# A two-layer transformer on one core: the stack of head group 1 loaded in steps, expert biases on VectorE, inverse roots of the layer norms on GpSimd

## The chip, the core and the metric

The kernel runs on one core of one Trainium2 chip. The metric is the device time of one execution in microseconds (us); lower is better. Of the core's engines, TensorE multiplies matrices, VectorE, ScalarE and GpSimd work on elements, and SyncE issues DMA transfers. Each engine runs its own list of instructions in order; semaphores make one list wait for another.

## What is computed

`x` has 2048 tokens of 256 numbers in float32. Two layers, each with two residual steps:

```python
x = x + attn0(layernorm(x))      # 16 heads of 16, causal
x = x + ffn0(layernorm(x))       # top-8 of 32 experts, merged to 8 dominant ones, silu(gate)*up
x = x + attn1(layernorm(x))      # 16 heads of 16, causal, ALiBi: scores - slope_h * |i - j|
x = x + ffn1(layernorm(x))       # top-2 of 8 experts, gelu, plus a shared expert

def _layernorm(x, eps=1e-05):
    return (x - mean(x)) / sqrt(var(x) + eps)

def ffn1(xf):                    # gates [n, 8]: softmax over the two largest logits, else 0
    h = gelu(einsum('nd,edh->neh', xf, w1) + b1)
    out_e = einsum('neh,ehd->ned', h, w2) + b2
    routed = einsum('ne,ned->nd', gates, out_e)
    return routed + gelu(xf @ shared_w1 + shared_b1) @ shared_w2 + shared_b2
```

What the change is about: `b2` enters the result as the sum over experts of `gates[n, e] * b2[e, :]`.

## The kernel before

The tokens are four blocks of 512 (`NB`), each four tiles of 128 (`TPB`). The residual `xs` stays in SBUF, tokens on partitions. The 16 heads are four groups of four heads. Each layer goes through these stages:

- **Projection.** Per block: norm, transposes, then q, k and v. ScalarE, VectorE and GpSimd cut q and k into three bf16 parts (top, middle, low: lines 635, 640, 558), whose sum keeps float32's accuracy. SyncE stores the parts to DRAM (`store_parts`, line 463) and, as soon as a block's heads 0 to 7 are there, loads the operands of group 0 from it (`load_parts`, lines 466 to 472).
- **The operand stack.** `q_stack` and `k_stack` hold on their partitions 96 rows of parts (six pairings of a q part with a k part, 16 numbers each), three rows for a maximum, and in layer 1 twelve rows of positions for ALiBi. There are two of each, for even and odd groups. A load takes the parts to their six places: 12 DMAs of 16 rows.
- **Attention.** Two passes interleaved. Pass A multiplies scores (line 807), VectorE takes the maximum over each key row's columns (line 1086); at the end of a block the row of maxima is turned (line 788), GpSimd cuts it into three bf16 rows (`split_max`, lines 569 to 577) and issues three small DMAs that put them into `q_stack` (line 581). Pass B multiplies scores again with these rows in the operands (lines 823 and 827), so they arrive with the maximum subtracted, ScalarE raises e to them (line 673), TensorE multiplies by the values (line 839), VectorE divides (line 1103), GpSimd stores.
- **Experts.** Norm, transposes (line 741), logits and gates (`route0`, `route1`). Then per block a loop over the hidden tiles `m`: TensorE computes the hidden units (lines 913, 921) and spreads the gates over the partitions (`spread`, line 900), ScalarE applies silu or gelu, VectorE multiplies the two (line 1229). Then the down products (lines 933 and 935), two tiles of tokens at a time, which VectorE adds into `xs` (line 1125).

The order of the attention is worked out ahead by `schedule()` (lines 129 to 193), which puts steps of pass A (`A_STEPS`: max steps and one `row` step per block) between the units of pass B by a small cost model; `ROWS_NS = 8500` is its time from a row's last step to the row's landing. Each engine walks that list, or the part of it in `SIDE_ORDER` for SyncE, GpSimd and VectorE.

The places that the change touches:

- **SyncE.** After the projection's last store, `load_stack(l, 1)` (line 502) loads all four blocks of group 1 at once; in layer 1 with two DMAs of position rows ahead. The expert weights of the layer (`load_mix`) follow at the row of block 2 in the list. Groups 2 and 3 are loaded when the group two before has left its stack.
- **Norm.** `ln_statistics` (line 1016) makes mean and variance on VectorE, ScalarE takes the square root (line 615), `ln_rows` (line 1032) inverts it on VectorE (line 1035), refines it by four short operations and normalizes four tiles (line 1052). Norm 0 and 2 precede the attentions, 1 and 3 the experts. In the experts the norm of block b+1 stands on VectorE in front of the mixture of block b, and its two transposes on TensorE behind m = 0 and m = 2 (`TR_AFTER`).
- **b2 (layer 1).** The gates go to TensorE twice: as three bf16 parts for `spread` (copied to `gT`, line 1211) and in float32 (`gate_rows_exact`, line 889, copied at line 1214). With the float32 rows, one product per token tile opens the down sum (line 933).

Of the kernel before, what the change touches and what calls it, by code (L numbers as in the profile page):

```python
# [42 lines left out]
Q_PARTS = (0, 0, 0, 1, 1, 2)  # L43
K_PARTS = (0, 1, 2, 0, 1, 0)
# [55 lines left out]
STACK_DMAS = 12  # L100
# [131 lines left out]
TR_AFTER = (0, 2)  # L232
# [19 lines left out]
def two_layers(nc, x, attn_w0, attn_w1, columns, rows, gate_up0, down0, merge0, dominant0,  # L252
               w1, w2, b2, sw1, sw2, place_q, place_k, ones, expert_of_row, out):
    with ExitStack() as ctx:
# [41 lines left out]
        rstd = sb("rstd", [P, TPB])  # L296
        ident = sb("ident", [P, P])
# [9 lines left out]
        b2_s = sb("b2_s", [E1, D])  # L307
# [20 lines left out]
        gTf = work[0:E1, 7168:7168 + TB]  # L328
# [4 lines left out]
        q_parts = nc.dram_tensor("q_parts", [3, NG, NB, HD, G, TB], BF16, kind="Internal").ap()  # L333
        k_parts = nc.dram_tensor("k_parts", [3, NG, NB, HD, G, TB], BF16, kind="Internal").ap()
# [15 lines left out]
        ln_root = sems("ln_root", 4)  # L350
        ln_xn = sems("ln_xn", 4)
# [41 lines left out]
        down_mm = sems("down_mm", 2)  # L393
        x_out = sem("x_out")

        SMALL = 3
        MIX_DMAS = 3 * G0 + sum(I0 * g % P + I0 > P for g in range(G0))
        CONST_POOL = 9
# [3 lines left out]
        SIDE = (2 + M0, 3 + E1)  # L402
        GATE_ITEMS = (2, 3)
# [5 lines left out]
        def _(sp):  # L409
# [20 lines left out]
            def load_small():  # L430
                sp.dma_start(b2_s[:, :], b2).then_inc(small_in, 16)
# [25 lines left out]
            def store_parts(l, b, n):  # L457
# [4 lines left out]
                for g in range(2):  # L462
                    sp.dma_start(parts[:, 2 * m + g, b, :, :, :].rearrange("r d h t -> (d h) r t"),
                                 qk_p[64 * g:64 * g + 64, n, :, :]).then_inc(pj_out[l][n], 16)
# [23 lines left out]
            for l in range(2):  # L488
# [13 lines left out]
                load_stack(l, 1)  # L502
                for what, n in SIDE_ORDER:
# [13 lines left out]
                if l == 0:  # L517
                    sp.wait_ge(acc_mm[0], NT // 2)
                    for n in range(4):
                        load_attn(1, n)  # L520
            for b in range(NB):
# [7 lines left out]
        def _(pool):  # L529
# [10 lines left out]
            pool.tensor_copy(ident_bf[:, :], ident[:, :]).then_inc(const_pool, 1)  # L540
            pool.memset(v_all[:, :, :, HD:HD + 1], 1.0).then_inc(const_pool, 1)
# [10 lines left out]

# [833 lines left out]
```

## Time and profile before

| | |
|---|---|
| time, median of 3 runs | 1459.59 us (1454.97 to 1463.5) |
| profiled execution | 1459.7 us, span 1457.8 us |
| TensorE busy | 1363.5 us, 94% of the span |
| VectorE busy | 967.9 us, 66% |
| ScalarE busy | 685.1 us, 47% |
| GpSimd busy | 202.2 us, 14% |
| mean granted TensorE clock | 0.956 |

The span runs from the first to the last instruction of the profile; the time of the execution is a little more. PE is TensorE, PEld its weight load, DVE VectorE, ACT ScalarE, POOL GpSimd, SP SyncE; SPq is SyncE's issue of a DMA. A busy share is a mean over stages with different limits, so the times of the change's parts are looked for in the stretches where they stand. `work` and `area` are the program's names of whole SBUF regions in which several buffers lie (`area` here the rows of maxima, the outputs or a normalized block; `work` the parts of q and k or the hidden units).

### The profile page before, as it was taken

To read this page: it belongs to the slowest core of one execution; us is meant where nothing else is said; L and a number is where in the kernel's file an instruction comes from. 1 tells how busy PE (TensorE), PEld (TensorE's weight loads), DVE (VectorE), ACT (ScalarE), POOL (GpSimd) and SP (SyncE) were. 2 spreads that over 40 slices of the span, in tenths; PEclk is the share of its full clock that TensorE was granted. 3 is DMA by queue.
4 is the path that set the end of the run, shared out by engine and by line. 5 is a ranking of instruction groups with operands and counts; after the bars stand their busy time and mean duration, and the time that the engine had idled before them with its cause. 6 is when DMAs were issued, how large, how long until landed. Compare 5 with 4: busy or idle time off the path is not lost.

```text
span 1457.8 us, 20051 instructions
## 1 busy us (share of the span) xinstructions
PE 1363.5 (94%) x7816; PEld 615.4 (42%) x7816; DVE 967.9 (66%) x1985; ACT 685.1 (47%) x856; POOL 202.2 (14%) x345
## 2 busy tenths in 40 slices
PE   6869999999999998999997899999999999899998
PEld 3423334333333244656553333333333334375565
DVE  5668889888898515454358788988888861423321
ACT  3324465666666762223132355666666676313211
POOL 2311231211211100001032104112112110100000
PEclk9978999999999998999998899999999999899999
DMA  5582105205100000100147510450440000000000
GB/s 173 150 128 51 30 5 66 34 5 75 25 5 9 9 1 4 42 1 16 50 116 135 92 33 6 50 62 5 54 58 5 8 5 4 4 4 11 15 15 15
DMA packets 40345, 57.50 MB, mean 39 GB/s; under 512 B 12608, under 2 KB 31304, under 8 KB 40136
## 3 DMA queue, kind: packets, MB, share of 16 engines
q1 hardware_dynamic: 35642, 51.62, 19.8%
q0 software_dynamic: 4608, 4.60, 1.5%
q8 instruction: 62, 1.02, 0.3%
q14 instruction: 33, 0.27, 0.1%
HBM read 36.92 MB, written 14.68 MB: 35 GB/s over the span
## 4 chain that ended last, share of the span: by engine, by line
PE 83%; DVE 10%; DMA 3%; ACT 2%; issue 1%; POOL 1%; SPq 0%; DVEq 0%; ACTq 0%
PE psum L839 18%; PE psum L807 16%; PE psum L823 15%; PE psum L935 9%; PE psum L913 6%; DVE mx L1086 5%; PE psum L921 5%; PE psum L765 3%; PE psum L858 2%; DMA q_stack<-area 2%; PE psum L827 2%; PE psum L811 2%; PE psum L773 2%; PE psum L871 1%; PE psum L741 1%; DVE area L1103 1%
## 5 line engine op out<-in xcount | busy, mean ns | idle before, releaser
L1086 DVE TENSOR_REDUCE mx<-psum 128x1 f32<-128x512 f32 (+3 forms) x1120 | 679.8, 666 | 78.8 <-PE psum L811 40.5
L673 ACT ACTIVATE work<-psum 128x1024 f32<-128x1024 f32 (+3 forms) x640 | 541.8, 893 | 398.3 <-PE psum L823 259.5
L807 PE MATMUL psum<-k_stack,q_stack 108*128 108x512 bf16 (+7 forms) x1280 | 391.1, 361 | 13.3 <-DVE mx L1086 11.7
L823 PE MATMUL psum<-q_stack,k_stack 99*128 99x512 bf16 (+7 forms) x1280 | 348.7, 354 | 21.1 <-DMA q_stack<-area 19.5
L839 PE MATMUL psum<-work,v_all 128*17 128x512 f32 (+3 forms) x2560 | 297.2, 537 | 6.6 <-DVE area L1103 6.1
L807 PEld LDWEIGHTS psum<-k_stack,q_stack 96*128 96x128 bf16 (+1 forms) x1280 | 115.8, 99 | 295.9 <-DVE mx L1086 234.7
L823 PEld LDWEIGHTS psum<-q_stack,k_stack 99*128 99x128 bf16 (+1 forms) x1280 | 118.6, 99 | 166.8 <-ACT work L673 60.9
L935 PE MATMUL psum<-w_mix,work 128*128 128x256 f32 x512 | 125.8, 406 | 0.9 <-DVE work L1229 0.9
L1125 DVE TENSOR_TENSOR xs<-psum,xs 128x512 f32<-128x512 f32 x32 | 22.1, 691 | 136.6 <-PE psum L935 88.3
L935 PEld LDWEIGHTS psum<-w_mix,work 128*128 128x128 f32 x512 | 102.9, 204 | 22.0 <-issue 5.8
L811 PE MATMUL psum<-tri,ident_bf 128*128 128x128 bf16 x512 | 102.3, 226 | 0.0
L1229 DVE TENSOR_TENSOR work<-psum,work 128x512 f32<-128x512 f32 x56 | 38.7, 692 | 92.2 <-PE psum L900 91.9
L827 PE MATMUL psum<-ident_bf,tri 128*128 128x128 bf16 x512 | 99.1, 219 | 0.0
L913 PE MATMUL psum<-xT,w_mix 128*128 128x512 f32 x192 | 88.5, 607 | 1.2 <-DVE work L1220 1.2
L839 PEld LDWEIGHTS psum<-work,v_all 128*17 128x17 f32 x2560 | 42.5, 95 | 100.5 <-issue 57.9
L921 PE MATMUL psum<-xT,w_mix 128*128 128x512 f32 x160 | 81.8, 640 | 0.0
L569 POOL TENSOR_TENSOR area<-area,zeros 16x128 bf16<-16x128 f32 x32 | 14.2, 444 | 438.5 <-DVE area L1097 438.5
L558 POOL TENSOR_TENSOR work<-qk_r,work 128x512 bf16<-128x512 f32 x32 | 36.6, 1157 | 238.5 <-ACT work L640 238.5
L588 POOL DMA_DIRECT2D xT<-area x32 | 17.9, 559 | 359.0 <-DVE area L1114 358.8
L765 PE MATMUL psum<-xT,w_attn 128*128 128x512 f32 x128 | 62.8, 628 | 0.7 <-ACT xT L619 0.7
L811 PEld LDWEIGHTS psum<-tri,ident_bf 128*128 128x128 bf16 x512 | 51.9, 101 | 17.0 <-issue 4.8
L827 PEld LDWEIGHTS psum<-ident_bf,tri 128*128 128x128 bf16 x512 | 50.2, 98 | 10.5
(114 smaller groups left out, 867.4 us busy)
## 6 DMA issues: line engine op xcount, KB each, us to landing
q_stack<-q_parts SPq DMA_DIRECT2D x36, 256.0 KB, 16.0
k_stack<-k_parts SPq DMA_DIRECT2D x36, 256.0 KB, 18.0
q_parts<-work SPq DMA_DIRECT2D x32, 192.0 KB, 2.7
k_parts<-work SPq DMA_DIRECT2D x32, 192.0 KB, 2.7
xT<-area POOLq DMA_DIRECT2D x32, 128.0 KB, 2.5
q_stack<-q_parts SPq DMA_DIRECT2D x48, 64.0 KB, 2.8
k_stack<-k_parts SPq DMA_DIRECT2D x48, 64.0 KB, 2.8
xs<-x SPq DMA_DIRECT2D x4, 512.0 KB, 7.4
```

The lines of the kernel that those rows point to most:

```text
L673: act.activation(probs[:, (2 * k + hh) % 4, :, 0:w], psum[:, 2 * hh:2 * hh + 2, 0:w], ACT.Exp).then_inc(at_exp[l], 1)
L765: last = pe.matmul(psum[:, bank, :], w_attn[:, which, k, m * P:(m + 1) * P], xT[:, k, b * TB:(b + 1) * TB], start=(k == 0), stop=(k == KD ...
L807: last = pe.matmul(dst, q_stack[0:KA[l], par, i // TPB, h0 + h, i % TPB * P:(i % TPB + 1) * P], k_stack[0:KA[l], par, s0 // TB, h0 + h, s0 ...
L811: last = pe.matmul(dst[:, w - P:w], ident_bf[:, :], tri[:, :], start=False, stop=True)
L823: last = pe.matmul(psum[:, h, 0:w], k_stack[0:KB[l], grp % 2, j // TPB, h, j % TPB * P:(j % TPB + 1) * P], q_stack[0:KB[l], grp % 2, b, h, ...
L827: last = pe.matmul(psum[:, h, 0:P], tri[:, :], ident_bf[:, :], start=False, stop=True)
L839: last = pe.matmul(psum[32 * h:32 * h + HD + 1, O_BANK, TB - w:TB], v_all[:, j, G * grp + h, :], probs[:, (2 * k + h // 2) % 4, h % 2, 0:w ...
L913: last = pe.matmul(psum[:, HID_BANKS[2 * (n % 2) + s], :], w[:, k, m * P:(m + 1) * P], xb(k), start=(k == 0), stop=(k == KD - 1))
L921: last = pe.matmul(psum[:, HID_BANKS[n % 4], :], w, xb(k), start=(k == 0), stop=(k == KD - 1))
L935: last = pe.matmul(dst, hidden[:, m, c0:c0 + P], w[:, m, :], start=(m == 0 and l == 0), stop=(m == mm - 1))
L1086: V.tensor_reduce(mx[:, h0:h0 + nh, i, s0 // TB], slot[:, 0:nh * w].rearrange("p (h c) -> p h c", h=nh), AX.X, ALU.max).then_inc(a_max[l], 1)
L1229: V.tensor_tensor(hidden[:, m, :], psum[:, SIDE_BANK, :], src[:, q % 2, :], ALU.mult).then_inc(hid_done[l], 1)
```

## The change

- **Stack.** The parts in DRAM are laid out block first, with part and row number next to each other, and the slots of the parts in SBUF are ordered so that pieces of one load that lie on neighbouring rows go in one DMA: 6 DMAs of 48, 32 and 16 rows in place of 12 of 16. `load_stack(l, 1)` is replaced: blocks 0 and 1 of group 1 are loaded when the row of block 0 (of group 0) has landed, block 2 when the row of block 1 has, block 3 when that of block 2 has. The position rows of group 1 stay where they were. `load_mix` moves from block 2's place in the list to block 5's.
- **Roots.** GpSimd raises variance + eps to the power -1/2 (`ln_root_of`); ScalarE's square root and VectorE's reciprocal are gone.
- **Norm in the loop.** In the experts the statistics of block b+1's norm stand behind step m = 0 of block b's mixture, its rows behind m = 1 in layer 0 and m = 2 in layer 1 (`LN_AFTER`); the transposes behind m = 2 and 3, and m = 4 and 6 (`TR_AFTER`).
- **b2.** `gate_rows_exact`, its copy and the products at line 933 are gone. SyncE loads `b2`, broadcast to 128 partitions (1 MB), over the even `q_stack` after the attention of layer 1. VectorE adds gate times `b2` row into `xs`: 32 operations of 128x256 a block, two in each of the eight steps of the loop and 16 behind it.

```diff
+STACK_PARTS = ((0, 0, 3), (3, 1, 3), (5, 2, 3)), ((0, 0, 3), (3, 0, 2), (5, 0, 1))
+PART_SLOTS = (2, 1, 0), (0, 1, 2)
-STACK_DMAS = 12
+STACK_DMAS = 6
-TR_AFTER = (0, 2)
+TR_AFTER = ((2, 3), (4, 6))
+LN_AFTER = ((0, 1), (0, 2))
...
-        q_parts = nc.dram_tensor("q_parts", [3, NG, NB, HD, G, TB], BF16, kind="Internal").ap()
+        q_parts = nc.dram_tensor("q_parts", [NB, NG, 3, HD, G, TB], BF16, kind="Internal").ap()
...
-                for n in range(6):
-                    at = slice(HD * n, HD * n + HD)
-                    for stack, parts, r in ((q_stack, q_parts, Q_PARTS[n]), (k_stack, k_parts, K_PARTS[n])):
-                        sp.dma_start(stack[at, group % 2, b0:b1, :, :].rearrange("d b h t -> d b (h t)"),
-                                     parts[r, group, b0:b1].rearrange("b d h t -> d b (h t)")).then_inc(signal, 16)
+                for stack, parts, pieces in ((q_stack, q_parts, STACK_PARTS[0]), (k_stack, k_parts, STACK_PARTS[1])):
+                    for n, r0, r1 in pieces:
+                        at = slice(HD * n, HD * (n + r1 - r0))
+                        sp.dma_start(stack[at, group % 2, b0:b1, :, :].rearrange("r b h t -> r b (h t)"),
+                                     parts[b0:b1, group, r0:r1].rearrange("b r d h t -> (r d) b (h t)")).then_inc(signal, 16)
...
-                load_stack(l, 1)
+                if l == 1:
+                    load_places(1)
...
-                        if blk == 2:
-                            sp.wait_ge(a_split[l], 3)
+                        if blk < NB - 1:
+                            sp.wait_ge(a_row[l][blk % 2], 48 * (blk // 2 + 1))
+                            for b in ((0, 1), (2,), (3,))[blk]:
+                                load_parts(1, b, b + 1, at_stack[l][1])
+                        elif blk == NB + 1:
+                            sp.wait_ge(a_split[l], blk + 1)
...
+                    sp.wait_ge(at_yn[1], NBLK)
+                    sp.dma_start(b2_rows.rearrange("p e c -> p (e c)"), b2.broadcast_to([P, E1 * D])).then_inc(b2_in, 16)
...
+            def ln_root_of(n, b):
+                pool.wait_ge(ln_var[n], b + 1)
+                pool.tensor_tensor(rstd[:, :], lnt[:, 0, :], neg_half[:, :], ALU.pow).then_inc(ln_root[n], 1)
...
-                act.activation(lnt[:, 1, :], lnt[:, 0, :], ACT.Sqrt).then_inc(ln_root[n], 1)
...
-                    if l == 1:
-                        pe.matmul(dst, gTf[:, c0:c0 + P], b2_s[:, :], start=True, stop=False)
...
-                V.reciprocal(rstd[:, :], lnt[:, 1, :]).then_inc(ln_stat[n], 1)
...
+            def add_expert_bias(b, half, e):
+                if half == 0 and e == 0:
+                    dve.wait_ge(xb_done[2], b + 1)
+                    dve.wait_ge(b2_in, 16)
+                elif e:
+                    dve.wait_ge(b2_add, 2 * (E1 * (2 * b + half) + e))
+                for q in (2 * half, 2 * half + 1):
+                    row = xs[:, TPB * b + q, :]
+                    V.scalar_tensor_tensor(row, b2_rows[:, e, :], rt[:, 5, q, e:e + 1], row, ALU.mult, ALU.add).then_inc(b2_add, 1)
...
                     V.tensor_tensor(hidden[:, m, :], psum[:, SIDE_BANK, :], src[:, q % 2, :], ALU.mult).then_inc(hid_done[l], 1)
+                    if l == 1:
+                        add_expert_bias(b, 0, m)
+                    if b + 1 < NB and m == LN_AFTER[l][0]:
+                        ln_statistics(2 * l + 1, b + 1)
+                    if b + 1 < NB and m == LN_AFTER[l][1]:
+                        ln_rows(2 * l + 1, b + 1)
...
-                    if b + 1 < NB:
-                        layer_norm(2 * l + 1, b + 1)
                     mixture(l, b)
...
+                    if l == 1:
+                        rest_of_bias(b)
```

What follows is the order of instructions at two places. A row is the source line, the operation, result and operands, the shape, and the semaphores waited for. First SyncE in layer 0, from the projection's last store (`k_parts<-work`) to the first instruction of the expert weights' load (`dom`), before:

```order
L463 DMA k_parts<-work 64x3x512 [waits pj_parts0]
L463 DMA k_parts<-work 64x3x512
L471 DMA q_stack<-q_parts 16x4x2048 [waits pj_out0_3,pj_out0_2]
L471 DMA k_stack<-k_parts 16x4x2048
...
L471 DMA k_stack<-k_parts 16x4x2048
L440 TENSOR_LOAD dom [waits dom_in,a_split0]
```

and now, where `a_row0_0` and `a_row0_1` count the landed rows of maxima of even and odd blocks:

```order
L468 DMA k_parts<-work 64x3x512 [waits pj_parts0]
L468 DMA k_parts<-work 64x3x512
L476 DMA q_stack<-q_parts 48x2048 [waits a_row0_0,pj_out0_3,pj_out0_2]
L476 DMA q_stack<-q_parts 32x2048
L476 DMA q_stack<-q_parts 16x2048
L476 DMA k_stack<-k_parts 48x2048
...
L476 DMA q_stack<-q_parts 48x2048 [waits a_row0_1]
...
L476 DMA q_stack<-q_parts 48x2048 [waits a_row0_0]
...
L445 TENSOR_LOAD dom [waits dom_in,a_split0]
```

The twelve loads of four blocks each have become four times six loads of one block, with two waits between them.

Second, VectorE in the experts of layer 1, block 0, between the last operation of the gates (`gparts`) and the multiplications of the loop (L1229 before, L1248 now). Before:

```order
L1146 CAST gparts<-rt 128x4x8
L1024 BN_STATS stats<-xs 128x6 x4
L1028 BN_AGGR mv<-stats 128x2 x4
L1030 TENSOR_SCALAR lnt<-mv 128x4
L1035 RECIPROCAL rstd<-lnt 128x4
...
L1052 TENSOR_SCALAR xn<-xs,mv,lnt 128x256 x4
L1211 COPY gT<-psum 24x512
L1214 COPY work<-psum 8x512
L1229 TENSOR_TENSOR work<-psum,work 128x512 x8
```

Now:

```order
L1159 CAST gparts<-rt 128x4x8
L1233 COPY gT<-psum 24x512
L1248 TENSOR_TENSOR work<-psum,work 128x512
L1222 SCALAR_TENSOR_TENSOR xs<-q_stack,rt,xs 128x256 x2
L1039 BN_STATS stats<-xs 128x6 x4
...
L1248 TENSOR_TENSOR work<-psum,work 128x512
L1222 SCALAR_TENSOR_TENSOR xs<-q_stack,rt,xs 128x256 x2
L1248 TENSOR_TENSOR work<-psum,work 128x512
L1222 SCALAR_TENSOR_TENSOR xs<-q_stack,rt,xs 128x256 x2
...
L1065 TENSOR_SCALAR xn<-xs,mv,lnt 128x256 x4
L1248 TENSOR_TENSOR work<-psum,work 128x512
L1222 SCALAR_TENSOR_TENSOR xs<-q_stack,rt,xs 128x256 x2
```

The next block's norm has moved from in front of the gates' copy into the loop, in two halves, and two bias operations (`xs<-q_stack,rt,xs`; the `b2` rows lie where `q_stack` was) stand behind each multiplication.

## Rows read from the trace of the kernel before

**Rows 1.** The page: busy time per engine, and the chain that ended last.

```profile
PE 1363.5 (94%) x7816; PEld 615.4 (42%) x7816; DVE 967.9 (66%) x1985; ACT 685.1 (47%) x856; POOL 202.2 (14%) x345
...
PE 83%; DVE 10%; DMA 3%; ACT 2%; issue 1%; POOL 1%; SPq 0%; DVEq 0%; ACTq 0%
```

**Rows 2.** TensorE's longest waits: us in total, times, longest us.

```profile
PE psum L823 <- DMA q_stack<-area: 19.5, 2, 9.8
```

**Rows 3.** Timeline of SyncE, layer 0: start us, us, line, operation, out<-in.

```profile
33.72 1.24 SPq L463 DMA_DIRECT2D k_parts<-work  x2
...
84.25 0.33 SPq L471 DMA_DIRECT2D q_stack<-q_parts  x1
...
89.30 0.43 SPq L471 DMA_DIRECT2D k_stack<-k_parts  x1
```

**Rows 4.** Timeline of GpSimd, the row of block 1.

```profile
89.70 1.48 POOL L581 DMA_DIRECT2D q_stack<-area  x3 [0.29 <-POOL area L577]
```

**Rows 5.** Timeline of TensorE, both layers: in brackets idle before, and releaser.

```profile
105.77 1.03 PE L823 MATMUL psum<-q_stack,k_stack 99*128 99x512 bf16 x2 [9.81 <-DMA q_stack<-area]
...
805.78 1.03 PE L823 MATMUL psum<-q_stack,k_stack 111*128 111x512 bf16 x2 [9.72 <-DMA q_stack<-area]
```

**Rows 6.** Windows: stretch, busy us per engine, PEclk, DMA share, GB/s.

```profile
90.00:100.00 10.00, 5.75 (x17) 1.65 (x17) 7.09 (x12) 0.00 (x0) 1.19 (x3) 0.52 1.05 118
100.00:110.00 10.00, 4.23 (x22) 1.94 (x23) 1.39 (x2) 2.05 (x2) 0.00 (x0) 0.50 1.04 114
```

**Rows 7.** Timeline of TensorE in the expert parts.

```profile
549.69 1.11 PE L741 MATMUL psum<-ident,xn 128*128 128x128 f32 x4 [3.52 <-DVE xn L1052]
...
1246.19 0.66 PE L741 MATMUL psum<-ident,xn 128*128 128x128 f32 x4 [3.53 <-DVE xn L1052]
...
1262.46 0.60 PE L889 MATMUL psum<-ident,rt 128*8 128x128 f32 x4 [1.25 <-DVE gT L1211]
1263.84 0.38 PE L900 MATMUL psum<-gT,spread 24*128 24x512 bf16 x1 [0.77 <-DVE work L1214]
...
1315.55 0.60 PE L889 MATMUL psum<-ident,rt 128*8 128x128 f32 x4
1316.92 0.39 PE L900 MATMUL psum<-gT,spread 24*128 24x512 bf16 x1 [0.78 <-DVE work L1214]
...
1319.59 0.38 PE L900 MATMUL psum<-gT,spread 24*128 24x512 bf16 x1
...
1321.82 0.39 PE L900 MATMUL psum<-gT,spread 24*128 24x512 bf16 x1
...
1438.25 0.69 PE L933 MATMUL psum<-b_s,work 8*128 8x256 f32 x2
1438.87 4.58 PE L935 MATMUL psum<-w_mix,work 128*128 128x256 f32 x20
```

**Rows 8.** Timeline of ScalarE: projection of block 1, and the end of layer 1's attention.

```profile
37.14 0.69 ACT L635 ACTIVATE work<-psum,cols 128x512 bf16<-128x512 f32 x1 [1.79 <-DMA k_parts<-work]
...
1242.21 1.28 ACT L615 ACT_TABLE_LOAD   x1
```

**Rows 9.** Lines view: shapes, count | busy us, mean ns | idle before, releasers.

```profile
L1229 DVE TENSOR_TENSOR work<-psum,work 128x512 f32<-128x512 f32 x56 | 38.7, 692 | 92.2 <-PE psum L900 91.9
...
L558 POOL TENSOR_TENSOR work<-qk_r,work 128x512 bf16<-128x512 f32 x32 | 36.6, 1157 | 238.5 <-ACT work L640 238.5
...
L551 POOL TENSOR_TENSOR xs<-xs,brow 128x1024 f32<-128x1024 f32 x12 | 27.9, 2348 | 109.6 <-DVE xn L1052 58.8 <-DVE area L1052 50.7
...
L1068 DVE SCALAR_TENSOR_TENSOR qk_r<-psum,cols,work 128x512 f32<-128x512 f32 x32 | 23.9, 749 | 29.8 <-ACT work L635 22.4 <-POOL work L558 7.5
...
L1024 DVE BATCH_NORM_STATS2 stats<-xs 128x6 f32<-128x256 f32 x64 | 22.3, 411 | 4.4 <-DMA xs<-x 4.4
...
L1052 DVE TENSOR_SCALAR xn<-xs,mv,lnt 128x256 f32<-128x256 f32 x44 | 15.2, 407 | 0.4
```

**Rows 10.** Timeline of VectorE at the start: the first norm.

```profile
8.73 0.18 DVE L1035 RECIPROCAL rstd<-lnt 128x4 f32<-128x4 f32 x1 [2.46 <-ACT lnt L615]
```

More of the change, by code:

```diff
@@ L306, in two_layers @@
         brow = sb("brow", [P, 5, D])
-        b2_s = sb("b2_s", [E1, D])
+        b2_rows = q_stack[:, 0, 0:2, :, :].rearrange("p b h t -> p (b h t)").bitcast(F32).rearrange("p (e c) -> p e c", e=E1)
         dom = sb("dom", [1, G0], I32)
@@ L327, in two_layers @@
         gT = sb("gT", [3 * E0, TB], BF16)
-        gTf = work[0:E1, 7168:7168 + TB]
-        q_parts = nc.dram_tensor("q_parts", [3, NG, NB, HD, G, TB], BF16, kind="Internal").ap()
-        k_parts = nc.dram_tensor("k_parts", [3, NG, NB, HD, G, TB], BF16, kind="Internal").ap()
+        q_parts = nc.dram_tensor("q_parts", [NB, NG, 3, HD, G, TB], BF16, kind="Internal").ap()
+        k_parts = nc.dram_tensor("k_parts", [NB, NG, 3, HD, G, TB], BF16, kind="Internal").ap()
         x_in = sems("x_in", NB)
@@ L590, in _ @@
             for l in range(2):
+                if l == 0:
+                    ln_root_of(0, 0)
+                    ln_root_of(0, 1)
+                else:
+                    ln_root_of(1, 1)
+                    ln_root_of(1, 2)
+                    ln_root_of(2, 0)
+                    ln_root_of(1, 3)
+                    ln_root_of(2, 1)
                 for b in range(NB):
+                    if l == 1 and b in (1, 2):
+                        ln_root_of(2, b + 1)
                     low_parts(l, b)
+                    if l == 0 and b < 2:
+                        ln_root_of(0, b + 2)
                     for n in range(PJ_ITEMS):
@@ L634, in top_part @@
                     act.wait_ge(pj_out[l][n], 32 * b)
-                act.activation(qk_p[:, n, 0, :], psum[:, PJ_BANKS[n], :], ACT.Identity, bias=bcol[:, l, which, m:m + 1]).then_inc(pj_top[l], 1)
+                act.activation(qk_p[:, n, PART_SLOTS[which][0], :], psum[:, PJ_BANKS[n], :], ACT.Identity, bias=bcol[:, l, which, m:m + 1]).then_inc(pj_top[l], 1)
             def middle_part(l, b, n):
@@ L883, in gate_rows @@
                 last.then_inc(side_mm[l], 1)
-            def gate_rows_exact(b):
-                pe.wait_ge(side_free[1], GATE_ITEMS[1] * b + 2)
-                for q in range(TPB):
-                    last = pe.transpose(psum[0:E1, SIDE_BANK, q * P:(q + 1) * P], rt[:, 5, q, 0:E1], ident[:, :])
-                last.then_inc(side_mm[1], 1)
             def spread(l, b, m):
@@ L931, in down_pair @@
                     dst = psum[:, ACC_BANKS[pair % 2], q * D:(q + 1) * D]
-                    if l == 1:
-                        pe.matmul(dst, gTf[:, c0:c0 + P], b2_s[:, :], start=True, stop=False)
                     for m in range(mm):
-                        last = pe.matmul(dst, hidden[:, m, c0:c0 + P], w[:, m, :], start=(m == 0 and l == 0), stop=(m == mm - 1))
+                        last = pe.matmul(dst, hidden[:, m, c0:c0 + P], w[:, m, :], start=(m == 0), stop=(m == mm - 1))
                 last.then_inc(down_mm[l], 1)
@@ L990, in _ @@
                             hidden_mm(l, b, m + ahead)
-                        if b + 1 < NB and m in TR_AFTER:
-                            transpose_part(2 * l + 1, b + 1, TR_AFTER.index(m))
+                        if b + 1 < NB and m in TR_AFTER[l]:
+                            transpose_part(2 * l + 1, b + 1, TR_AFTER[l].index(m))
                     if b + 1 < NB:
@@ L1067, in project @@
                             dve.wait_ge(pj_parts[l], count - 1)
-                        V.scalar_tensor_tensor(qk_r[:, n % 2, :], bank, bcol[:, l, which, m:m + 1], qk_p[:, n, 0, :],
+                        V.scalar_tensor_tensor(qk_r[:, n % 2, :], bank, bcol[:, l, which, m:m + 1], qk_p[:, n, PART_SLOTS[which][0], :],
                                                ALU.add, ALU.subtract).then_inc(pj_free[l], 1)
@@ L1122, in add_acc @@
                     if l == 1:
-                        dve.wait_ge(xb_done[2], pair // 2 + 1)
+                        dve.wait_ge(b2_add, TPB * E1 * (pair // 2 + 1))
                 xv = xs[:, 2 * pair:2 * pair + 2, :]
@@ L1229, in mixture, with rest_of_bias @@
                     V.tensor_tensor(hidden[:, m, :], psum[:, SIDE_BANK, :], src[:, q % 2, :], ALU.mult).then_inc(hid_done[l], 1)
+                    if l == 1:
[4 more added lines that the diff above has]
+                        ln_rows(2 * l + 1, b + 1)
+            def rest_of_bias(b):
+                for e in range(E1):
+                    add_expert_bias(b, 1, e)
             def first_constants():
```

68 lines of the change are left out of this document (28 added, 40 removed).

## Prediction

> **What bounds the kernel now.** I read the page's shares first: TensorE is busy 94% of the 1457.8 us span and holds 83% of the chain that ended last [rows 1]. So only two kinds of edit pay: those that take an idle stretch of TensorE away, and those that take instructions off it. Second, the waits: two waits of TensorE at the scores (line 823) on the small DMA `q_stack<-area` are 19.5 us together, by far its longest [rows 2]. Third, the stretches around them and around the two expert parts, engine by engine. There the reader is to see who is late, and by how much.
>
> The first stall: from 84.25 us SyncE issues 12 loads of 256 KB, the whole stack of head group 1 [rows 3], 3.1 MB. At 89.70 GpSimd issues three row DMAs that block 1 of group 0 needs [rows 4]. They land behind the loads: TensorE ran dry at 105.77 - 9.81 = 95.96 and starts again at 105.77; in layer 1 the same, 9.72 us [rows 5]. In that stretch the DMA engines are full (share 1.05 and 1.04) and move 118 and 114 GB/s; the granted clock is 0.52 and 0.50, the lower level, 1.2 GHz [rows 6].
>
> **The change part by part**, against the profiled execution (1459.7 us, 1.9 us outside its span; the median is 1459.59, so the two are one).
>
> *Stack of group 1 in steps.* The loads go out block by block: blocks 0 and 1 after the row of block 0 has landed, block 2 after that of block 1, block 3 after that of block 2, each as 6 DMAs of 48, 32 and 16 rows where 12 of 16 rows stood. Half of the bytes (1.57 MB) now lie ahead of the row of block 1. At 118 GB/s that is 13.3 us. SyncE also gets there earlier, since each block of the projection has six issues where it had twelve, and twelve take 5.5 us (84.25 to 89.73) [rows 3]: 2.7 us less. So it starts near 84.25 - 2.7 = 81.5 and ends near 94.9, and the row, issued at 89.70, lands about when TensorE runs dry (95.96): gain 9.5 of 9.8. In layer 1 two place loads (0.43 MB, 3.7 us at that rate) go ahead of them, so the row is some 2 us late: gain 8 of 9.7. Together -17.5. The bounds: where nothing starts earlier and the row waits for the last byte and the place loads, 3.5 in each layer, -7; where nothing is left of either wait, -19.5. What is late next: the row of block 2 meets no load any more, and TensorE had no gap there. The expert weights of the layer move from block 2's row to that of block 5, hundreds of us before they are read. SyncE waits in order, and what is queued behind its waits (the later blocks of group 1, these weights) has that room.
>
> The same rows bear on a rule of the Trainium skill (SBUF — State Buffer, "Door 1: The DMA port swizzle"): bandwidth depends on how many of the 16 ports the partitions of a transfer reach, and 16 neighbouring partitions reach four. Four sixteenths of the page's 435 GB/s are 109, close to the 114 to 118 seen; pieces of 48 rows would reach eight ports and drain faster. By that rule (an estimate from the page) the layer 1 gap goes too and the sum is 2 us lower.
>
> *Layer norm ahead of the expert parts.* TensorE ends the attention, then waits 3.52 us in layer 0 and 3.53 in layer 1 for normalized rows [rows 7], because ScalarE can load the square root's table (1.28 us) only after its last exponential [rows 8]. Now GpSimd raises to the power -1/2 as soon as the variance is there, with exponentials still to come, and VectorE's rows are done while TensorE still works: -7.0. What ends the next wait is the copy of the transposes, as before.
>
> *Exact gate rows and b2 products off TensorE (layer 1).* In block 0 the transposes of line 889 and the waits around them are 1.25 + 0.60 + 0.77 = 2.6 us; in blocks 1 to 3 they take from 1315.55 to 1316.92, 1.37 each [rows 7]: -6.7. This counts on VectorE copying `gT` at once, which it does, since the norm of the next block no longer stands ahead of the mixture. The b2 products: 1438.25 to 1438.87 is 0.62 us for one of 16 token tiles [rows 7]: -9.9.
>
> *What VectorE gets for that.* 128 scalar_tensor_tensor of 128x256. The trace has none; 0.41 us is a 128x256 tensor_scalar in SBUF and 0.75 the same operation at twice the columns from PSUM [rows 9]. I take 0.40, near the first. A step of the expert loop is then 0.69 + 2 x 0.40 + about 0.1 = 1.6 us on VectorE beside 2.23 on TensorE (1319.59 to 1321.82) [rows 7]: hidden. The next block's norm is not wholly: four statistics and four normalizing operations of 0.41 each [rows 9] and eight short ones like the reciprocal's 0.18 [rows 10], some 4 us in two halves; slack is 0.6 a step, and I charge 1 us in each of three blocks, +3, with bounds 0 and +8. The 16 operations behind the mixture (6.5 us) lie beside four tiles of down products of 4.58 us [rows 7]. The b2 load (1 MB, 9 us at 118 GB/s) may start when the last output is divided and is wanted behind the first gate product; these stood near 1242 and 1264 [rows 7, 8], and with 6 us saved between them and some 3 for the last output 12 us are left; if late, it holds the second step only.
>
> Here a rule of the Trainium skill speaks against the change (SBUF — State Buffer, "SBUF: two separate sides"): a VectorE operation with two SBUF inputs and a GpSimd operation that reads SBUF lock each other out for a whole instruction. GpSimd's row add takes 2.35 us [rows 9] and falls beside a bias step once in each of three blocks; by the rule (an estimate from the page and that row) up to 2 us a block more. No row of before has such a pair.
>
> *The start.* VectorE waits 2.46 us for the first root (the weights' scaling and a table load stand ahead of it on ScalarE), then 0.18 for the reciprocal [rows 10]. The power operation isn't in the trace: from below almost nothing, from above the 1.16 us of GpSimd's 128x512 subtraction [rows 9]. I take 0.5 for 128x4, and get 2.64 - 0.5 - 0.2 = -1.9. ScalarE's 1.79 us wait for `k_parts<-work` [rows 8] is a store that SyncE issues behind twelve loads, at 33.72 [rows 3]; 2.7 us earlier, it is gone: -1.8. Together -3.7, bounds -1 and -4.5. The other norms wait for GpSimd as they did for ScalarE: nothing.
>
> Sum: -17.5 - 7.0 - 6.7 - 9.9 + 3.0 - 3.7 = -41.8; 1459.7 - 41.8 = 1418. I leave out the clock: at the lower level between 90 and 110 us and after each attention it may fall for a shorter time once TensorE waits less; up to 8 us more.
>
> **Rivals.** (1) The row still lands late, because half of the stack is yet ahead of it and a queue once filled is drained first; for: 16 us from issue to landing before; against: only half the bytes, issued earlier. Then -7 in place of -17.5: 1428. (2) VectorE becomes the bound of layer 1's expert loop: at 0.75 us a bias operation a step is 0.69 + 1.5 + 0.1 = 2.3 us, over TensorE's 2.23, and the norm's 4 us and the row add's 2.35 are all exposed: about 7 us in three blocks, +20 in place of +3 with the last steps' excess: 1436. Against: 0.41 for the nearest row. (3) Slower: the power on GpSimd is a long routine. Five norms wait for it with nothing beside them (four in layer 0's projection, one in layer 1's), six in the expert loops have some 3 us of cover, so a power of p us costs about 5p + 6(p - 3). That eats 42 us from p = 5.5 on; at 7 us the time is about 1474. For: no row shows the operation. Against: 512 subtractions a partition take 1.16 us there, and 4 powers would have to take five times that. (4) The change doesn't do what it says, in that the wait only moves to the next row: the schedule of steps is the same and the row of block 2 had none; 1435 if so.
>
> **How the numbers follow.** Forecast 1418: 0.67. Rival 1: 0.16. Rival 2: 0.07. Rival 4: 0.04. Rival 3: 0.06, of which 0.04 lies over the old time and 0.02 within 7 us of it. 0.5% (7 us) is about what a measurement of this kernel tells from no change. Faster 0.94, same 0.02, slower 0.04. Fast end: both waits gone (-2), the clock (-8), nothing lost in the loops (-3): 1405. Slow end: the row late as in rival 1 (+10.5), the loops +8 in place of +3, the start -1: 1437, which takes in rivals 2 and 4.
>
> **What would show it.** The wait of the scores on the row DMA: under 3 us each in place of 9.8 and 9.7; no square root table loads; TensorE's gap behind each attention under 0.5 us; lines of exact gate rows and b2 gone; power operations under 1 us; the bias operations near 0.4 us and the steps of layer 1's loop still 2.23 us apart, save two a block. Powers of several us, or steps at VectorE's pace, would prove it wrong.

## The result, and the profile after

The changed kernel takes 1405.81 us (median of 4 runs, 1405.72 to 1407.41) where the kernel before took 1460.45 beside it: ratio 0.9632, 95% interval 0.9602 to 0.9663. Run again later with three other kernels it took 1402.58 us (5 runs, 1399.88 to 1405.53), ratio 0.9612 (0.9591 to 0.9633). The forecast of 1418 was 12 us too high. The range (1405 to 1437) held the first median by less than 1 us and missed the second by 2.4.

The page of the changed kernel, busy time and chain, against [rows 1]:

```profile
PE 1338.7 (95%) x7768; PEld 602.9 (43%) x7768; DVE 1019.4 (73%) x2093; ACT 664.0 (47%) x826; POOL 218.8 (16%) x362
...
PE 84%; DVE 12%; issue 1%; ACT 1%; POOL 1%; DMA 1%; DVEq 0%; POOLq 0%
```

TensorE lost 24.8 us of busy time, VectorE gained 51.5, and the chain holds 1% of DMA where it held 3%. TensorE's waits in the changed kernel, against [rows 2] (the scores are line 846 now):

```profile
PE psum L830 <- DVE mx L1099: 13.4, 40, 2.5
PE psum L764 <- DVE xn L1065: 9.9, 1, 9.9
...
PE psum L846 <- ACT work L700: 1.3, 4, 0.3
```

The wait on the row's DMA, 19.5 us, is gone from the list; the 9.9 us are the first norm of the program. How it went, by the timelines of the changed kernel (engines mixed, by time), against [rows 3 to 5]:

```profile
85.03 1.35 SPq L476 DMA_DIRECT2D k_stack<-k_parts  x3
...
88.30 1.48 POOL L600 DMA_DIRECT2D q_stack<-area  x3 [0.29 <-POOL area L596]
...
90.89 1.23 SPq L476 DMA_DIRECT2D q_stack<-q_parts  x3
...
94.36 1.06 PE L846 MATMUL psum<-q_stack,k_stack 99*128 99x512 bf16 x2
...
774.72 1.48 POOL L600 DMA_DIRECT2D q_stack<-area  x3 [0.29 <-POOL area L596]
...
781.05 1.23 SPq L476 DMA_DIRECT2D q_stack<-q_parts  x3
781.08 1.03 PE L846 MATMUL psum<-q_stack,k_stack 111*128 111x512 bf16 x2
```

SyncE issues the last load of blocks 0 and 1 by 86.4. GpSimd issues the row of block 1 at 88.30, and SyncE, which waits for it to land, goes on at 90.89: 2.6 us where it took 16. TensorE comes to the scores at 94.36 and 781.08 without a wait (no bracket). In layer 1 that is a near thing: there the row takes 6.3 us, from 774.72 to 781.05, and TensorE arrives as it lands (so too in the second profile, at 778.46 and 778.49). The stretch before the scores of layer 0, in the windows view (PE, PEld, DVE, ACT, POOL, then clock, DMA share, GB/s), against [rows 6]:

```profile
84.00:88.00 4.00, 2.69 (x16) 0.65 (x8) 3.51 (x8) 0.34 (x2) 2.15 (x5) 1.00 1.00 236
```

With the DMA engines as full as before the loads move 236 GB/s, not 114 to 118; over the whole load, 1.57 MB from 80.42 to 89.5, it is 173. Now the expert parts, timelines of the changed kernel, against [rows 7]:

```profile
536.08 0.66 PE L764 MATMUL psum<-ident,xn 128*128 128x128 f32 x4 [0.69 <-ACT xT L651]
...
1218.40 0.66 PE L764 MATMUL psum<-ident,xn 128*128 128x128 f32 x4 [0.69 <-ACT xT L651]
...
1237.88 2.34 POOL L565 TENSOR_TENSOR xs<-xs,brow 128x1024 f32<-128x1024 f32 x1 [3.82 <-DVE xn L1065]
1238.31 2.59 DVE L1222 SCALAR_TENSOR_TENSOR xs<-q_stack,rt,xs 128x256 f32<-128x256 f32 x2
1238.46 0.38 PE L917 MATMUL psum<-gT,spread 24*128 24x512 bf16 x1 [0.30 <-DVE work L1248]
...
1241.56 0.38 PE L917 MATMUL psum<-gT,spread 24*128 24x512 bf16 x1 [0.37 <-DVE work L1248]
...
1382.48 17.53 PE L950 MATMUL psum<-w_mix,work 128*128 128x256 f32 x80 [0.85 <-DVE work L1248]
```

The waits of 3.5 us for the norm are gone; the 0.69 is a copy that stood there before too. In layer 1's loop VectorE is late twice in a block (0.30 and 0.37 us here). A pair of bias operations takes 2.59 us beside GpSimd's row add. The lines view of the changed kernel, for the new operations:

```profile
L570 POOL TENSOR_TENSOR rstd<-lnt,neg_half 128x4 f32<-128x4 f32 x16 | 16.3, 1017 | 305.0 <-DVE lnt L1045 305.0
...
L1222 DVE SCALAR_TENSOR_TENSOR xs<-q_stack,rt,xs 128x256 f32<-128x256 f32 x128 | 60.9, 519 | 1.0
```

A power takes 1.02 us. The mean of 519 ns for a bias operation is 0.48 for 125 of them and 2.19 for three, one in each of three blocks, all three beside a row add.

The rest is the clock. The granted clock over the span, in 40 slices, of the page before:

```profile
PEclk9978999999999998999998899999999999899999
```

and after:

```profile
PEclk9989899999999999999999999999999999999999
```

A slice is 36 us. The dips behind the two attentions (slices 16 and 35 before) and those at the start of layer 1's attention (22 and 23) no longer show; in the second profile of the changed kernel slice 23 dips again. The lower stretch that lay at 90.4 to 110.9 us is now at 88.5 to 98.7. Adding up the trace's stretches at the lower level, 1.2 GHz, and TensorE's busy time in them: 101.0 us before, 77.6 after (74.7 in the second profile). Half of that is lost to the clock: 50.5 and 38.8. Where it came back is below, in the part on the prediction.

### The profile page after: what moved, and what is told of

The parts are those of the page before. It is cut to its first block, busy times and chain, and to the rows that moved or that the text cites. A ratio compares the mean times of both kernels' runs of the same rounds, so it can differ in the third digit from the quotient of the medians.

```text
span 1404.1 us, 20003 instructions
## 1 busy us (share of the span) xinstructions
PE 1338.7 (95%) x7768; PEld 602.9 (43%) x7768; DVE 1019.4 (73%) x2093; ACT 664.0 (47%) x826; POOL 218.8 (16%) x362
## 4 chain that ended last, share of the span: by engine, by line
PE 84%; DVE 12%; issue 1%; ACT 1%; POOL 1%; DMA 1%; DVEq 0%; POOLq 0%
PE psum L862 19%; PE psum L830 17%; PE psum L846 16%; PE psum L950 9%; PE psum L930 6%; DVE mx L1099 6%; PE psum L938 3%; PE psum L788 3%; PE psum L881 2%; PE psum L850 2%; PE psum L796 2%; PE psum L834 2%; DVE area L1116 1%; PE psum L894 1%; DVE work L1248 1%
## 5 line engine op out<-in xcount | busy, mean ns | idle before, releaser
L950 PE MATMUL psum<-w_mix,work 128*128 128x256 f32 x512 | 122.2, 403 | 1.8 <-DVE work L1248 1.8
L862 PEld LDWEIGHTS psum<-work,v_all 128*17 128x17 f32 x2560 | 42.5, 95 | 100.6 <-issue 57.8
L1248 DVE TENSOR_TENSOR work<-psum,work 128x512 f32<-128x512 f32 x56 | 38.6, 690 | 49.6 <-PE psum L917 49.3
L570 POOL TENSOR_TENSOR rstd<-lnt,neg_half 128x4 f32<-128x4 f32 x16 | 16.3, 1017 | 305.0 <-DVE lnt L1045 305.0
L721 ACT ACTIVATE work<-psum,cols 128x512 f32<-128x512 f32 x32 | 22.0, 687 | 85.6 <-DVE work L1248 44.5
L1222 DVE SCALAR_TENSOR_TENSOR xs<-q_stack,rt,xs 128x256 f32<-128x256 f32 x128 | 60.9, 519 | 1.0
```

Source lines behind the costliest of these rows:

```text
L862: last = pe.matmul(psum[32 * h:32 * h + HD + 1, O_BANK, TB - w:TB], v_all[:, j, G * grp + h, :], probs[:, (2 * k + h // 2) % 4, h % 2, 0:w ...
L950: last = pe.matmul(dst, hidden[:, m, c0:c0 + P], w[:, m, :], start=(m == 0), stop=(m == mm - 1))
L1222: V.scalar_tensor_tensor(row, b2_rows[:, e, :], rt[:, 5, q, e:e + 1], row, ALU.mult, ALU.add).then_inc(b2_add, 1)
```

## The experiments

Times are medians. The three sets ran on different chips; `before` ran beside each (1460.3, 1459.4 and 1458.8).

### The stack alone

The kernel before, with the stack's edits and nothing else.

> The kernel before with the change's stack part alone: 6 DMAs of 48, 32 and 16 rows a load, group 1 loaded block by block behind the rows, expert weights at block 5's row; norms, roots and b2 as before. My accounting from the two traces: TensorE's two waits for the row of maxima (9.8 and 9.7 us) go, -19.5, and with them some 3 us that TensorE worked at the lower clock around them; the start keeps its root on ScalarE. So 1460 - 19.5 - 3 = about 1437, both waits under 1 us. Rival: the waits went by the other parts (earlier start, norm); then one of them stays and the time is 1445 or more.

```diff
-                load_stack(l, 1)
+                if l == 1:
+                    load_places(1)
...
+                            for b in ((0, 1), (2,), (3,))[blk]:
+                                load_parts(1, b, b + 1, at_stack[l][1])
```

1435.92 us (1435.51 to 1437.26), ratio 0.9836 (0.982 to 0.9853): 24.4 us of the 54.6, as expected, and no wait for the row is left. TensorE's idle time is 21.2 us shorter than before, what it loses to the clock 2.6 (47.9). ScalarE's wait for the store [rows 8] went too, in the timeline of this kernel:

```profile
35.16 0.68 ACT L640 ACTIVATE work<-psum,cols 128x512 bf16<-128x512 f32 x1
36.29 0.63 ACT L645 ACTIVATE work<-qk_r 128x512 bf16<-128x512 f32 x1 [0.45 <-DVE qk_r L1073]
```

The 1.79 us in front of line 640's third part are gone, but the next instruction waits 0.45 for VectorE, and TensorE's gap behind it fell by 1.15 only (3.03 to 1.88).

### Steps or pieces

Two edits lie in the stack: the order (in steps) and the pieces (48, 32 and 16 rows). The changed kernel with each undone, and both.

> The changed kernel, with all four blocks of group 1 loaded at once behind the projection again, but in the wide pieces (6 DMAs of 48, 32 and 16 rows). Theory A, the bytes ahead of the row decide and the pieces matter little: 3.1 MB at the 114 to 118 GB/s of before, the waits are back at 8 to 10 us each, 1405.8 + 19 + some 5 us of lower clock = 1425 to 1431. Theory B, the wide pieces drain faster (in the changed kernel 1.57 MB went out from 80.4 to 88.7 us, 190 GB/s): 3.1 MB are gone 16.5 us after some 81, so the row lands near 98 where TensorE runs dry near 94.5, 3 to 4 us each: 1412 to 1415.

```diff
-                if l == 1:
-                    load_places(1)
+                load_stack(l, 1)
```

> The changed kernel with group 1 in steps, but each load in 12 DMAs of 16 rows as before. Theory A (bytes ahead decide): half the bytes are ahead of the row, no wait in layer 0 and at most 1 in layer 1, 1406 to 1408. Theory B (the pieces' width decides): 1.57 MB at 118 GB/s are 13 us from some 82 on, SyncE's twelve issues a block (5.5 us) are back and store later; row of block 1 near 96 to 97 in layer 0 and 2 to 3 us later in layer 1: waits of 2 and 4 us, and ScalarE's 1.8 us wait for a store again: 1411 to 1416.

```diff
-                    for n, r0, r1 in pieces:
-                        at = slice(HD * n, HD * (n + r1 - r0))
+                    for n, r0, r1 in [(n + r - r0, r, r + 1) for n, r0, r1 in pieces for r in range(r0, r1)]:
+                        at = slice(HD * n, HD * n + HD)
```

> The changed kernel with the old loads altogether: group 1 at once, 12 DMAs of 16 rows. Both theories: the waits of before are back, 9 to 11 us each, and lower clock around them: 1405.8 + 20 + 3 to 6 = 1428 to 1432. If it stays under 1420, the waits went by something else in the change (the earlier start, the roots).

(Its edit is the two above together.) At once with wide pieces: 1417.79 us (1413.28 to 1424.11). In steps with 16 rows: 1401.19 (1399.32 to 1403.98). At once with 16 rows: 1418.84 (1414.63 to 1419.63). TensorE at the scores of both layers, in the timeline of the kernel that loads at once in wide pieces:

```profile
100.16 1.03 PE L841 MATMUL psum<-q_stack,k_stack 99*128 99x512 bf16 x2 [6.01 <-DMA q_stack<-area]
...
788.84 1.03 PE L841 MATMUL psum<-q_stack,k_stack 111*128 111x512 bf16 x2 [5.54 <-DMA q_stack<-area]
```

Its loads, in the windows view:

```profile
90.00:100.00 10.00, 4.15 (x8) 0.66 (x7) 5.28 (x9) 0.00 (x0) 0.00 (x0) 0.50 1.04 159
```

At once, 16 rows, the timeline:

```profile
102.47 1.03 PE L841 MATMUL psum<-q_stack,k_stack 99*128 99x512 bf16 x2 [8.62 <-DMA q_stack<-area]
...
793.12 1.03 PE L841 MATMUL psum<-q_stack,k_stack 111*128 111x512 bf16 x2 [7.37 <-DMA q_stack<-area]
```

and the windows view:

```profile
94.00:104.00 10.00, 1.53 (x7) 0.85 (x8) 0.98 (x2) 0.46 (x1) 0.00 (x0) 0.50 1.05 129
```

In steps, 16 rows, the timeline:

```profile
779.60 1.03 PE L846 MATMUL psum<-q_stack,k_stack 111*128 111x512 bf16 x2 [1.22 <-DMA q_stack<-area]
```

and the windows view:

```profile
84.00:88.00 4.00, 2.98 (x24) 1.07 (x22) 3.51 (x8) 0.66 (x2) 1.50 (x4) 1.00 0.43 112
88.00:92.00 4.00, 3.38 (x14) 1.37 (x14) 4.00 (x8) 0.00 (x0) 2.14 (x5) 0.68 0.58 140
```

The steps decide: with them the wait is 0 in layer 0 and at most 1.22 in layer 1, whatever the pieces; without them it is 6.01 and 5.54, or 8.62 and 7.37. Wide pieces alone take 2.6 and 1.8 us off the waits; in full engines they drain at 159 GB/s against 129. So neither theory held whole. At once with wide pieces lies between the two (6 us of waiting where A had 8 to 10 and B 3 to 4); in steps with 16 rows the waits of B (2 and 4 us) did not come, and the time is under the ranges of both.

In layer 0 the 16-row loads in steps don't fill the DMA engines (share 0.43 and 0.58): SyncE hands out one of 64 KB every 0.46 us, and a row issued among them lands within 3.5 us. In layer 1 the place loads go ahead, the engines are full (share 1.04 at 772 to 776 us), and the row lands 7.4 us after its issue; that is the wait of 1.22.

The old waits cost 13.0 us in time (1418.84 to 1405.81) with 16.0 us of waiting, and not 20 to 25 as I had expected. My sign for "something else took the waits", a time under 1420, was set wrong: the time is under it, and the waits are there. (They are 1.2 and 2.4 us shorter than before; which other part did that no run separates.) The profiled executions, 8.7 us apart, show why: TensorE idles 15.0 us longer, but is busy at the lower level for 67.9 us in place of 77.6, since much of the lower clock falls on time in which it waits anyway.

That 16 rows in steps came out 4.6 us under the changed kernel isn't shown to be due to the pieces. The two traces differ in the time at the lower clock (71.7 and 78.5 us); the changed kernel was run again for that (below) and took 1399.9 to 1405.5.

### b2 back on TensorE, and no bias operations

> The changed kernel with b2 as it was before: exact gate rows and the products that open the down sums on TensorE, no bias operations on VectorE. By my terms: gate rows 4 x 1.37 = 5.5, b2 products 9.9, less the gaps of 0.67, 0.69 and 0.70 us that the loops now have because VectorE is late, 2.1: +13.3, about 1419, give or take 3 for the clock. Rival: what TensorE gave up came back as waits for VectorE (bias operations before the down sums are added); then the difference is under 6: 1406 to 1411.

```diff
+                    if l == 1:
+                        pe.matmul(dst, gTf[:, c0:c0 + P], b2_s[:, :], start=True, stop=False)
...
-                    if l == 1:
-                        add_expert_bias(b, 0, m)
```

1418.47 us (1417.95 to 1420.67), +12.7: as expected. TensorE's idle time is the same (61.1 us against 61.3: the loops' gaps stand against the waits for the exact rows' copy), its busy time at the full clock's rate is 14.1 us longer. So, on balance, nothing of what TensorE gave up came back as a wait.

> The changed kernel without the 128 bias operations; it leaves b2 out of the result, the load of b2 stays. What remains is what they cost. By my terms the three gaps in the expert loops go, 2.1 us: 1403 to 1404, give or take 3 for the clock. Rival: they also hold the logits and the down sums; then 8 or more: under 1398.

```diff
-                    if l == 1:
-                        add_expert_bias(b, 0, m)
...
-                    if l == 1:
-                        rest_of_bias(b)
```

1401.20 us (1398.71 to 1402.79), -4.6 against the first runs of the changed kernel, -1.4 against the second. TensorE's waits for VectorE at `spread`, first in the changed kernel, then in this one:

```profile
PE psum L917 <- DVE work L1248: 5.5, 10, 0.9
...
PE psum L917 <- DVE work L1249: 3.4, 4, 0.9
```

The two gaps in each of three loops (together 0.67, 0.69 and 0.70) are gone, and in the experts of layer 1 nothing else; 2.1 us are what the bias operations cost, the rest is within what the clock moves between runs.

### The norm in front of the mixture, and the power twice

> The changed kernel with the next block's norm in front of the mixture again (in both layers), with its root on GpSimd. Theory: the copy of the gates to gT in block 0 waits for the norm and its power, some 1.3 + 1.0 us in layer 1 and as much in layer 0, the 2.1 us of gaps in layer 1's loop go: 1405 to 1410. Rival: in every block the norm and the power (5.3 us) stand ahead of the copy while TensorE has some 5.5 us of hidden units to do, and the gates come late each time: 1412 or more.

```diff
-                    if b + 1 < NB and m == LN_AFTER[l][0]:
-                        ln_statistics(2 * l + 1, b + 1)
...
                 for b in range(NB):
+                    if b + 1 < NB:
+                        layer_norm(2 * l + 1, b + 1)
                     mixture(l, b)
```

1408.14 us (1404.05 to 1410.89), inside the expectation. TensorE's waits for the copy of the gates, layer 1, blocks 0 to 2:

```profile
1233.85 0.60 PE L917 MATMUL psum<-gT,spread 24*128 24x512 bf16 x1 [2.79 <-DVE gT L1233]
...
1281.24 0.39 PE L917 MATMUL psum<-gT,spread 24*128 24x512 bf16 x1 [0.54 <-DVE gT L1233]
...
1326.25 0.39 PE L917 MATMUL psum<-gT,spread 24*128 24x512 bf16 x1 [0.54 <-DVE gT L1233]
```

Block 0 pays 2.8 us, two others 0.54, and the loop's gaps (2.1 us) go: 1.8 us for the norm's place in layer 1. In layer 0 TensorE's idle time ahead of the first gate product grew by 2.6. By the times of these runs it can't be told from no change.

> The changed kernel with each power operation run twice (the first into a spare buffer), so each root comes 1.02 us later. By my rival 3, five norms have nothing beside them and the loops hide 3 us: +5, 1410 to 1412. If all are hidden: 1405 to 1407. If all sixteen are on the path: 1421 or more.

```diff
+                pool.tensor_tensor(pow_more[:, :], lnt[:, 0, :], neg_half[:, :], ALU.pow)
                 pool.tensor_tensor(rstd[:, :], lnt[:, 0, :], neg_half[:, :], ALU.pow).then_inc(ln_root[n], 1)
```

1407.11 us (1405.7 to 1408.65): +1.3 against the first runs of the changed kernel, and not 5; against the second runs it is +4.5, so the times alone don't settle it. VectorE's first wait, in the timeline of this kernel:

```profile
8.67 0.16 DVE L1052 TENSOR_TENSOR lnt<-rstd 128x4 f32<-128x4 f32 x1 [2.21 <-POOL rstd L572]
```

is 1.0 us longer than the changed kernel's 1.21, but TensorE's idle time grew by 1.5 us in all, 1.1 of it there. So most of what I had called exposed is hidden. In layer 1 TensorE now waits 0.49 us for the row, which came just in time before.

### Three versions that go on from the change

The changed kernel again, and three versions, each built on the one before.

> The changed kernel once more, beside the next three. In steps with 16 rows it took 1401.2, with wide pieces 1405.8, and the stages of the two profiles differ by the clock alone (78.5 us at the lower level against 71.7). If that is all, this run shows the same spread: a median between 1401 and 1407. If the wide pieces themselves cost 4 us, the median stays at 1405 to 1407 with every run above 1404.

> The changed kernel, with the shared expert's bias added once to the eight rows of b2 (the gates of a token sum to 1) on GpSimd during the last attention, b2 loaded at the end of group 2, and the four row adds of GpSimd in the expert loops gone. If the bias operation of 2.19 us (0.48 elsewhere) is that long because GpSimd's row add runs beside it, all bias operations take 0.48 now and the second gap of each loop (0.37 us) goes: 1.1 us less than the run before it. Rival: the long operation has another cause (the first wait for b2 or the norm); then one of 2 us stays and the time with it.

```diff
+                            pool.tensor_tensor(b2_rows, b2_rows, brow[:, 4:5, :].broadcast_to([P, E1, D]), ALU.add).then_inc(b2_sum, 1)
...
-                        add_row(2, 4, b, ln_xn[3], TPB * (b + 1))
```

> The kernel before this one with the norm of block 3 ahead of both attentions cut in two: statistics where they were, rows behind the second product of block 2's projection, so that VectorE doesn't wait 1.13 us for the power. If TensorE's 2.5 us wait for the maxima there comes from that norm, it falls to about 1 in each layer: 2 to 3 us less. Rival: VectorE is the bound in that stretch and the wait moves to the next maxima: no change within 1 us.

```diff
             def project(l, b):
                 for n in range(PJ_ITEMS):
+                    if b == 2 and n == ROWS_AT:
+                        ln_rows(2 * l, NB - 1)
```

> The kernel before this one with the norm's rows in layer 1's loop behind m = 4 in place of m = 2, and its transposes behind 6 and 7. VectorE has 2.23 - 0.69 - 0.79 = 0.75 us to spare in a step, so five steps hold the norm's two halves (4.1 us) to within 0.4: the first gap (0.30) of each loop goes too, 0.9 us less than the run before it. Rival: the transposes, now late, make the logits of the next block wait: up to 1 us a block more.

```diff
-TR_AFTER = ((2, 3), (4, 6))
+TR_AFTER = ((2, 3), (6, 7))
-LN_AFTER = ((0, 1), (0, 2))
+LN_AFTER = ((0, 1), (0, 4))
```

Beside each other: the changed kernel 1402.58, ratio 0.9612 (0.9591 to 0.9633); the row folded 1398.92 (1398.78 to 1402.84), 0.9601 (0.9581 to 0.962); with late rows 1400.14 (1396.49 to 1405.45), 0.9589 (0.957 to 0.9608); with the later loop 1401.24 (1400.39 to 1407.24), 0.9617 (0.9594 to 0.964). The intervals overlap: none is shown to be faster than the changed kernel. The traces still answer the questions. The row folded, lines view:

```profile
L1225 DVE SCALAR_TENSOR_TENSOR xs<-q_stack,rt,xs 128x256 f32<-128x256 f32 x128 | 55.8, 479 | 1.0
```

and GpSimd's one addition in its timeline, during the last attention:

```profile
1166.34 4.56 POOL L636 TENSOR_TENSOR q_stack<-q_stack,brow 128x2048 f32<-128x2048 f32 x1
```

With the row add away from the loops no bias operation is longer than 0.49, and the second gap of each loop is gone (idle in a loop 0.30 to 0.33 in place of 0.67 to 0.71): the long ones were GpSimd's. Late rows, timeline of TensorE:

```profile
51.00 0.39 PE L834 MATMUL psum<-k_stack,q_stack 96*128 96x512 bf16 x1 [2.01 <-DVE mx L1105]
```

The wait of 2.5 us moved on to the next maxima and is 2.0, as the rival said: VectorE bounds that stretch. The later loop leaves 0.19 in each, but a new wait of 0.37 for the transposes in each of three blocks takes that back; the logits wait 0.69 for ScalarE's copy where they waited 0.95 for VectorE (timeline of TensorE):

```profile
1240.47 0.66 PE L768 MATMUL psum<-ident,xn 128*128 128x128 f32 x4 [0.37 <-ACT xT L655]
...
1287.65 1.95 PE L898 MATMUL psum<-cols,xT 128*128 128x8 f32 x16 [0.69 <-ACT xT L655]
```

## Why the prediction held, and what it left out

By the two profiles, whose spans differ by 53.7 us: TensorE's idle time fell from 90.2 to 61.3 (the wait at the start included, the 4.1 us behind its last product left out), its work at the full clock's rate from 1313.0 to 1299.9, and what it lost to the lower clock from 50.5 to 38.8. That is 28.9 + 13.1 + 11.7 = 53.7. Against the terms of the sum:

| term | predicted | measured |
|---|---|---|
| waits for the row [rows 5] | -17.5 | -19.5, no wait left |
| norm ahead of the expert parts | -7.0 | -7.05 (3.52 and 3.53 gone) |
| exact gate rows and b2 products | -16.6 | -17.5: idle 1.25 + 0.77 + 3 x 0.78 = 4.4, work 13.1 |
| VectorE in the loops | +3.0 | +2.1 (0.67 + 0.69 + 0.70) |
| start | -3.7 | -0.6: first norm -1.4, store -0.5, later norms +1.3 |
| sum | -41.8 | -42.5 |
| clock | not counted, up to -8 | -11.7 |

So the sum stands to within 1 us, in part by luck: the start brought 3.1 us less than charged, the rows, the exact gate rows with the b2 products and the loops together 3.8 more. The step that failed is "I leave out the clock", with "up to 8 us more" for a bound: it gave back 11.7. The windows view of three stretches at the lower level, the row's of layer 0 and those behind the two attentions, before:

```profile
90.40:110.90 20.50, 10.54 (x40) 3.85 (x41) 8.89 (x16) 2.05 (x2) 0.79 (x2) 0.50 1.05 116
547.80:561.50 13.70, 10.34 (x30) 6.99 (x31) 7.51 (x33) 4.07 (x5) 0.56 (x1) 0.50 0.03 10
1247.50:1257.80 10.30, 9.49 (x26) 6.32 (x27) 4.91 (x32) 3.37 (x4) 2.91 (x2) 0.50 0.03 13
```

and after:

```profile
88.50:98.70 10.20, 10.15 (x39) 3.75 (x40) 8.59 (x15) 2.05 (x2) 1.28 (x3) 0.50 0.29 78
539.00:542.50 3.50, 3.50 (x9) 1.95 (x9) 2.19 (x17) 1.59 (x2) 0.00 (x0) 0.51 0.00 0
1221.70:1225.10 3.40, 3.40 (x6) 1.32 (x6) 2.93 (x23) 1.49 (x2) 0.98 (x1) 0.50 0.69 272
```

The stretch of [rows 6] is half as long, but it gave back almost nothing: the half that is gone is the half in which TensorE waited, and its busy time there is 10.5 us before and 10.2 after (layer 1: 10.7, then 6.7, and 10.2 in the second profile). Most of the gain stands behind the attentions, where the norm's waits were. What is lost there fell from 5.15 to 1.71 us in layer 0 and, with a second short stretch, from 6.4 to 1.7 in layer 1; another 3.4 came in layer 1's expert loops. The kernel with the stack alone still loses 47.9 us in all, 4.7 in the stretch right behind each attention; the one with b2 back on TensorE loses 39.8, 1.7 in each of these stretches. So with the norm's two waits of 3.5 us some 6 us went by the clock too (no run takes these waits away alone), and with the row's two waits of 9.8 and 9.7 under 3. These are single profiles: in those of the changed kernel and of its versions without a long wait for the row, the loss lies between 34.7 and 42.2.

Three more steps, point by point.

**The row.** The mechanism was right, half the bytes ahead and an earlier start; SyncE began at 80.42 where I had 81.5. The rate was not: 173 GB/s over the load (236 in full engines) in place of 118, so the loads were through by 89.5 and not at 94.9, and layer 1's row was in time, with nothing to spare. The bound of -7 does not follow from the figures beside it: a start at 84.25, 13.3 us of loads and 3.7 of place loads leave a gain of some 12. Here the rule that I had set beside the sum (the Trainium skill, SBUF — State Buffer, "Door 1: The DMA port swizzle") is borne out in its direction: with 16-row pieces full engines moved 129 GB/s, with wide ones 159 in the same order of loads. What the traces add is that in steps it hardly matters: layer 1's wait is 1.22 with the former and none with the latter.

**VectorE's price.** A bias operation took 0.48 and not 0.40, and the steps held their 2.23 us all the same, but for two a block. The exclusive lock (the Trainium skill, SBUF — State Buffer, "SBUF: two separate sides") is real here: 2.19 us beside the row add, 0.48 elsewhere, 0.48 again when the row add is gone. Of its 1.7 us only 0.37 a block reached TensorE. The same row add ran beside VectorE's maxima from PSUM without stretching them (0.68). A power beside six bias operations left them at 0.48, though it reads SBUF too: there the trace doesn't agree with the rule.

**The start.** Mis-sized twice. The power is 1.02 us, twice my value though within its bounds, so in the norms ahead of the attentions VectorE waits 1.12 in place of 0.27 and a reciprocal of 0.18: 0.65 us later in each layer, which I had at nothing. And the store's wait, 1.79, was shared with a wait for VectorE right behind it: 1.15 of it came back in the stack's kernel, 0.52 in the changed one, where the power takes the difference (VectorE's wait before that norm's rows is 1.12 there, 0.27 in the stack's kernel).

**The rivals.** Rival 1 (the row still late) is what the kernels without steps show: 6 to 9 us. Rival 2 is seen only as two short gaps in each of three blocks: 2.1 us, 1.1 of it by the lock, not 20. Rival 3's mechanism exists, but a microsecond of power costs about 1.5, not 5 us and more. Rival 4 did not come: no row of the changed kernel is waited for longer than 0.13 us.

## What to carry to other kernels

When a small transfer waits behind a big one that nobody needs yet, cut the big one and let the small one's landing release the next piece; making the big one drain faster is second. Work moved to an engine with slack is nearly free while its step stays under the bound's step, but look in the same stretch for a GpSimd operation on SBUF: one such cost a VectorE operation 1.7 us. Where a change removes waits of TensorE, charge the clock by TensorE's busy time at the lower level around them, not by the length of the stretch: a wait inside such a stretch loses nothing to the clock, and here the short waits behind the attentions mattered more to it than the long ones.

## What the runs showed of the hardware that was not expected

- A power of 128x4 on GpSimd takes 1.02 us, nearly as long as a subtraction of 128x512 there (1.16), and doesn't hold up VectorE's operations with two SBUF inputs (0.48 beside it).
- In layer 0, loads of 16 rows and 64 KB, issued every 0.46 us, kept the DMA engines at a share of 0.43 to 0.58; the same bytes in pieces of 48, 32 and 16 rows filled them (1.00, 236 GB/s).
- The same program's time moves with the granted clock from execution to execution: 1399.88 at 0.975, 1405.53 at 0.972, in one set of runs. Differences under 5 us between versions of this kernel are for the traces to settle.
- Of 20.5 us at the lower level around the row's wait TensorE was busy for 10.5; without the wait the stretch is 10.2 us long and TensorE busy for all of it.
